# Smaller first context pieces, key squares read from PSUM, a key ring of 13, half projection tiles beside the first scores

### Which function is being tuned?

```python
kv = concatenate([context, latents])              # 2048 + 128 rows = 17 tiles of 128
q  = rms_norm(latents @ Wq, q_norm_w)             # 32 heads of 128
k  = rms_norm(kv @ Wk, k_norm_w); v = kv @ Wv     # 8 groups of 128
scores = q k^T / sqrt(128)                        # 4 heads share one group's k and v
out = softmax(scores) @ v
x = x + out @ Wo                                  # latents = layernorm(x)
x = x + mamba2(layernorm(x))
x = x + linear_lora(layernorm(x))
```

### What does the change do?

- The context comes in nine pieces: two of 128 columns, then seven of 256. The load of `x` follows piece 1 and those of Wq and the norm weights follow piece 4 (before: ahead of piece 0, and after piece 1). The layernorm of `x`, its transposes and the first query projection stand one or two tiles later.
- `key_squares` takes one operand from the PSUM bank and the other from the copy. A bank is written again only after `k_ms_ok`, the squares, where it was `v_ok`, the copy.
- The key ring has 13 slots and runs on over the groups.
- In stage `g = -1` seven projection tiles are done as halves (6 matmuls), one half behind each of 14 score tiles, and three more between the scores and the first weighted values; group 0 then has none at its first two tiles.
- `res_odd` goes, and with it its final addition; all heads are added to `res`.
- In the last group GpSimd adds 8 exponentials (was 11) and VectorE 7 additions (was 4), all behind its last `shifted`; the reciprocal of the sums comes after `o_lo`.

```diff
...
 SW = HPG * Q
-HALF = 256
-HALVES = CTX // HALF
+PIECES = [(0, 128), (128, 256)] + [(n, n + 256) for n in range(256, CTX, 256)]
 KT_BATCH = 4
...
 KT_SLOTS = 2 * KT_BATCH + 1
-KRAW_SLOTS = 2 * KT_BATCH + 1
+KRAW_SLOTS = 13
 SUMS = TILES - 1
-POOL_SUMS_LAST = 11
+POOL_SUMS_LAST = 8
 RMS_EPS = 1e-6
...
         res = sb("res", [P, DM])
-        res_odd = sb("res_odd", [P, DM])
         xn = sb("xn", [P, DM])
...
         small_in = sem("small_in")
-        ctx_in = [sem(f"ctx_in{n}") for n in range(HALVES)]
+        ctx_in = [sem(f"ctx_in{n}") for n in range(len(PIECES))]
         wkv_in = sem("wkv_in")
...
         def key_slot(n):
-            return 2 * TILES + n % TILES % KRAW_SLOTS
-
-        def kraw_tile_before(n):
-
-            g, j = divmod(n, TILES)
-            if j >= KRAW_SLOTS:
-                return n - KRAW_SLOTS
-            if g == 0:
-                return -1
-            return (g - 1) * TILES + max(t for t in range(TILES) if t % KRAW_SLOTS == j)
+            return 2 * TILES + n % KRAW_SLOTS
...
         def kraw_batches_before(n):
-            before = kraw_tile_before(n)
-            return batch_of(before) + 1 if before >= 0 else 0
+            return batch_of(n - KRAW_SLOTS) + 1 if n >= KRAW_SLOTS else 0
...
-            if g == -1 and j in (5, 6, 7, 9, 11, 13):
-                return [TILES + (5, 6, 7, 9, 11, 13).index(j)]
+            if g == -1:
+                return [TILES + j // 2] if j < 14 and j % 2 else []
+            if g == 0 and j < 2:
+                return []
             if 0 <= g < GROUPS - 1 and j <= 8:
...
             if g == -1:
-                return [TILES + 6, TILES + 7]
+                return [TILES + 7, TILES + 8, TILES + 9]
             return [(g + 2) * TILES + 7] if g < GROUPS - 2 else []
...
-        FIRST_WQ_STEPS = (1, 2, 3, 4)
+        FIRST_WQ_STEPS = (4, 5, 6, 7)
...
             by_chunk = pe_in[:, :, :].rearrange("p t n -> p (t n)").rearrange("p (c n) -> p c n", c=DC)
-            return by_chunk[:, :, n * HALF:(n + 1) * HALF]
+            return by_chunk[:, :, slice(*PIECES[n])]
...
             load(wkv_raw, wkv[0], wkv_in)
-            for n in range(HALVES):
-                if n == 0:
+            for n, (first, end) in enumerate(PIECES):
+                sp.dma_start(staged(n), ctx_t[:, :, first:end]).then_inc(ctx_in[n], 16)
+                if n == 1:
                     sp.dma_start(res[:, :], x).then_inc(x_in, 16)
-                sp.dma_start(staged(n), ctx_t[:, :, n * HALF:(n + 1) * HALF]).then_inc(ctx_in[n], 16)
-                if n == 1:
+                if n == 4:
                     load(wx_raw, wq[0], wx_in)
...
             key_roots(1)
+            for half in range(2):
+                kv_weights_lo(1, half)
+            key_roots(2)
             for k in range(4):
                 lo_quarter(wq_hi_ok, 1, k, wq_hi, wq_lo, wq_ok)
-            key_roots(2)
-            for half in range(2):
-                kv_weights_lo(1, half)
             for B in (3, 4):
...
                     act.wait_ge(k_tp, kraw_batches_before(n))
-                    act.wait_ge(k_ms_ok, kraw_tile_before(n) + 1)
+                    act.wait_ge(k_ms_ok, n - KRAW_SLOTS + 1)
                 if g >= 2:
...
                 elif j == 0:
-                    act.wait_ge(ctx_lo_ok, HALVES)
+                    act.wait_ge(ctx_lo_ok, len(PIECES))
                 nc.scalar.activation(pe_in[:, j, :], score_bank(n)[:, :], ACT.Copy, scale=k_rs[g % 2][:, j:j + 1])\
...
                 act.wait_ge(ctx_in[n], 16)
-                hi_part(kv_hi[:, :, n * HALF:(n + 1) * HALF], staged(n), ctx_hi_ok)
+                hi_part(kv_hi[:, :, slice(*PIECES[n])], staged(n), ctx_hi_ok)
...
             kv_weights_hi(0)
-            context_hi(0)
-            context_hi(1)
+            for n in range(3):
+                context_hi(n)
             for j in range(TILES):
...
                     keys_hi((j - 6) // 4)
-                if j == 7:
+                if j == 9:
                     queries_squares(0)
-                if j == 9:
+                if j == 11:
                     queries_normed(0)
+                if j == 14:
+                    queries_hi(0)
                 keys_values_out(j)
-                if j % 2 == 0 and j // 2 + 2 < HALVES:
-                    context_hi(j // 2 + 2)
-                if j == 3:
+                if j % 2 == 0 and j // 2 + 3 < len(PIECES):
+                    context_hi(j // 2 + 3)
+                if j == 5:
                     act.wait_ge(ln_tp, 1)
...
                     hi_quarter(0, FIRST_WQ_STEPS.index(j), wq_hi, wq_hi_ok, 0)
-                if j == 12:
-                    queries_hi(0)
-                if 11 <= j < 15:
-                    hi_quarter(1, j - 11, wq_hi, wq_hi_ok, wx_loads_before_wq(1))
-                if j == 15:
+                if j == 10:
                     kv_weights_hi(1)
+                if 13 <= j < 17:
+                    hi_quarter(1, j - 13, wq_hi, wq_hi_ok, wx_loads_before_wq(1))
...
                         scores_out((g + 1) * TILES + j)
-                for n in kv_at(g, TILES - 1) + kv_between(g)[:1]:
+                for n in kv_at(g, TILES - 1) + kv_between(g)[:2]:
                     keys_values_out(n)
...
                     exps(g + 1, 0)
-                for n in kv_between(g)[1:]:
+                for n in kv_between(g)[2:]:
                     keys_values_out(n)
...
-            def layernorm(n):
+            def layernorm_statistics():
                 link(nc.vector.bn_stats(stats[:, :], res[:, :]))
...
                 nc.vector.tensor_scalar(mv[:, 1:2], mv[:, 1:2], LN_EPS, None, ALU.add).then_inc(ln_var, 1)
+
+            def layernorm_rows(n):
                 dve.wait_ge(ln_rs, n)
...
                 g, j = divmod(n, TILES)
-                key = kvn[:, key_slot(n), :]
+                key, from_bank = kvn[:, key_slot(n), :], kv_bank(n)[:, HD:2 * HD]
                 dve.wait_ge(v_ok, n + 1)
...
                     dve.wait_ge(k_ms_ok, n)
-                nc.vector.scalar_tensor_tensor(out=junk[:, :], in0=key, scalar=1.0 / HD, in1=key, op0=ALU.mult, op1=ALU.mult,
+                nc.vector.scalar_tensor_tensor(out=junk[:, :], in0=from_bank, scalar=1.0 / HD, in1=key, op0=ALU.mult, op1=ALU.mult,
                                                accum_out=k_ms[g % 2][:, j:j + 1]).then_inc(k_ms_ok, 1)
...
-                to = (res, res_odd)[h % 2]
                 dve.wait_ge(wo_done, g * HPG + h + 1)
-                dve.wait_ge(res_ok, g * HPG + h)
+                dve.wait_ge(res_ok, g * HPG + h + 1)
                 if h == 0:
                     dve.wait_ge(inv_ok, g + 1)
-                nc.vector.scalar_tensor_tensor(out=to[:, :], in0=wo_bank(g, h)[:, :], scalar=inv_sum[:, h:h + 1],
-                                               in1=to[:, :], op0=ALU.mult, op1=ALU.add).then_inc(res_ok, 1)
+                nc.vector.scalar_tensor_tensor(out=res[:, :], in0=wo_bank(g, h)[:, :], scalar=inv_sum[:, h:h + 1],
+                                               in1=res[:, :], op0=ALU.mult, op1=ALU.add).then_inc(res_ok, 1)
...
             dve.sem_inc(res_ok, 1)
-            link(nc.vector.memset(res_odd[:, :], 0.0))
             def context_lo(n):
-                s = slice(n * HALF, (n + 1) * HALF)
+                s = slice(*PIECES[n])
                 dve.wait_ge(ctx_hi_ok, n + 1)
...
             lo_part(wkv_lo[0][:, :, :], wkv_raw[:, :, :], wkv_hi[0][:, :, :], wkv_ok)
-            context_lo(0)
-            context_lo(1)
-            dve.wait_ge(x_in, 16)
-            dve.wait_ge(const_ok, 5)
-            layernorm(1)
+            for n in range(3):
+                context_lo(n)
             for j in range(TILES):
...
                 key_squares(j)
-                if j % 2 == 0 and j // 2 + 2 < HALVES:
-                    context_lo(j // 2 + 2)
-                if j == 3:
+                if j % 2 == 0 and j // 2 + 3 < len(PIECES):
+                    context_lo(j // 2 + 3)
+                if j == 1:
+                    dve.wait_ge(x_in, 16)
+                    layernorm_statistics()
+                if j == 2:
+                    dve.wait_ge(const_ok, 5)
+                    layernorm_rows(1)
+                if j == 5:
                     dve.wait_ge(xt_hi_ok, 1)
...
                             xt_lo_ok)
-                if j == 7:
+                if j == 8:
                     dve.wait_ge(small_in, 32)
...
                                             ALU.mult, ALU.mult).then_inc(qkw_ok, 1)
-                if j == 13:
+                if j == 14:
                     dve.wait_ge(qkw_ok, 1)
...
                         keys_lo(B)
-                    if last and POOL_SUMS_LAST + 2 <= j + 1 < TILES:
-                        exps_summed(j + 1)
                     if more2 and j == query_step(g) + 7:
                         queries_lo(g + 2)
-                    if g >= 0 and j == TILES - 1:
+                    if last and j == TILES - 4:
```

(54 more changed lines are left out.)

### What does the profiler show before the change?

The page is one execution under the profiler, slowest core; times in us unless marked ns, Lnnn a source line. Parts: engine busy times, 40 slices in busy tenths (PEclk is TensorE's granted clock), DMA queues, the critical chain, the costliest instruction groups (busy, mean ns, idle before and its releaser), DMA issues.

```text
span 662.5 us, 11156 instructions
## 1 busy us (share of the span) xinstructions
PE 639.5 (97%) x3710; PEld 511.3 (77%) x3710; DVE 436.2 (66%) x895; ACT 400.2 (60%) x813; POOL 400.5 (60%) x385
## 2 busy tenths in 40 slices
PE   7998899999999999999999999999988999999997
PEld 6887687888788778878887887788644898888753
DVE  4765685586658567755866585677776689656632
ACT  4666577556746664775567466746753489777630
POOL 0561287557837782875478377837946269986530
PEclk9999999999999999999999999999998999999999
DMA  8520011102010210101020101101570586467100
GB/s 291 190 97 1 1 64 33 64 1 97 17 47 2 96 64 1 65 33 64 0 96 13 52 3 64 64 1 65 203 305 0 214 315 248 154 252 268 43 1 16
DMA packets 13977, 59.73 MB, mean 90 GB/s; under 512 B 2096, under 2 KB 6576, under 8 KB 8032
## 3 DMA queue, kind: packets, MB, share of 16 engines
q1 hardware_dynamic: 13920, 59.01, 24.2%
HBM read 58.75 MB, written 0.26 MB: 89 GB/s over the span
## 4 chain that ended last, share of the span: by engine, by line
PE 77%; DVE 10%; ACT 4%; issue 3%; POOL 3%; DMA 1%; SPq 1%; DVEq 0%; POOLq 0%; ACTq 0%
PE bank L1202 16%; PE bank L1204 15%; PE bank L1203 15%; PE bank L1304 15%; PE bank L1393 4%; PE bank L1435 3%; DVE cacc L1119 2%; POOL xn L566 2%; PE bank L1264 2%; DVE pe_in L975 2%; DVE top L959 2%; PE bank L1498 2%; DMA pe_in<-in_ctx_t 1%; PE bank L1317 1%; ACT cacc L833 1%
## 5 line engine op out<-in xcount | busy, mean ns | idle before, releaser
L718 ACT ACTIVATE pe_in<-bank,k_rs 128x512 f32<-128x512 f32 x136 | 93.9, 690 | 123.9 <-DVE top L959 111.1
L566 POOL TENSOR_TENSOR xn<-xn,pe_in 128x512 f32<-128x512 f32 x115 | 149.2, 1297 | 20.1 <-ACT pe_in L724 15.3
L1202 PE MATMUL bank<-wkv_hi,kv_hi 128*128 128x256 f32 x544 | 155.3, 285 | 4.0 <-DVE kv_lo L916 2.6
L1204 PE MATMUL bank<-wkv_hi,kv_lo 128*128 128x256 f32 x544 | 153.8, 283 | 0.0
L1203 PE MATMUL bank<-wkv_lo,kv_hi 128*128 128x256 f32 x544 | 153.5, 282 | 0.0
L932 DVE SCALAR_TENSOR_TENSOR junk<-kvn 128x128 bf16<-128x128 f32 x136 | 82.3, 605 | 88.2 <-ACT kvn L679 87.9
L1304 PE MATMUL bank<-pe_in,kvn 128*128 128x512 f32 x272 | 138.1, 597 | 0.4
L959 DVE SCALAR_TENSOR_TENSOR top<-bank,k_rs,top 128x512 f32<-128x512 f32 x128 | 95.8, 748 | 35.0 <-PE bank L1204 33.6
L1202 PEld LDWEIGHTS bank<-wkv_hi,kv_hi 128*128 128x128 f32 x544 | 103.2, 190 | 9.0 <-ACT kvn L679 2.9
L1203 PEld LDWEIGHTS bank<-wkv_lo,kv_hi 128*128 128x128 f32 x544 | 103.2, 190 | 4.6
L1204 PEld LDWEIGHTS bank<-wkv_hi,kv_lo 128*128 128x128 f32 x544 | 103.3, 190 | 0.0
(11 more groups left out here) (174 smaller groups left out, 1103.3 us busy)
## 6 DMA issues: line engine op xcount, KB each, us to landing
w_in<-in_w_xbc SPq DMA_DIRECT2D x12, 1024.0 KB, 7.1
wx_raw<-in_wq SPq DMA_DIRECT2D x8, 1024.0 KB, 4.8
wx_raw<-in_wo SPq DMA_DIRECT2D x8, 1024.0 KB, 4.7
w_in<-in_w_gate SPq DMA_DIRECT2D x8, 1024.0 KB, 6.0
w_in<-in_w_out SPq DMA_DIRECT2D x8, 1024.0 KB, 4.8
wkv_raw<-in_wkv SPq DMA_DIRECT2D x8, 512.0 KB, 3.2
pe_in<-in_ctx_t SPq DMA_DIRECT2D x8, 512.0 KB, 9.4
gate<-in_norm_w SPq DMA_DIRECT2D x1, 2048.0 KB, 7.6
```

Of the source, the lines that this page charges most:

```text
L566: nc.gpsimd.tensor_tensor(xn[:, :], before, pe_in[:, j, :], ALU.add).then_inc(sum_ok, 1)
L718: nc.scalar.activation(pe_in[:, j, :], score_bank(n)[:, :], ACT.Copy, scale=k_rs[g % 2][:, j:j + 1])\
L1202: nc.tensor.matmul(dst, a_hi, b_hi, start=start, stop=False)
L1204: return nc.tensor.matmul(dst, a_lo, b_hi, start=False, stop=stop)
```

### How long did it take before?

| | before |
|---|---|
| median of 3 runs | 668.17 us (666.50 to 668.28) |
| profiled execution, its own time | 664.25 us |
| its span | 662.5 us |
| PE (TensorE) busy | 639.5 us, 97% |
| DVE (VectorE) / ACT (ScalarE) / POOL (GpSimd) busy | 436.2 / 400.2 / 400.5 us |
| PE busy from 0 to 80 us | 68.24 us |
| PE busy from 120 to 460 us | 339.72 of 340 us |
| granted PE clock, 500 to 520 us | 0.83 (1.00 in the stretches before it) |
| key squares, L932 on DVE, 136 of them | 605 ns each with the read of the accumulator; without it 274 min, 294 median, 1420 max |
| one projection tile on PE (12 matmuls) | 1.43 us (79.47 to 80.90 us) |
| running maximum, L959 on DVE | 748 ns |

### What happened to the run time?

Faster: a run takes 0.58% less time than it did.

| | before | after |
|---|---|---|
| median, 20 runs each | 665.16 us (663.83 to 669.39) | 661.98 us (659.03 to 665.84) |
| ratio of the times, 95% interval | | 0.9942 (0.9927 to 0.9957) |
| profiled execution, its own time | 664.25 us | 662.05 us |
| its span | 662.5 us | 660.3 us |
| VectorE busy | 436.2 us | 394.3 us |

The kernel is faster by 0.58%, which is 3.9 us; the two medians differ by 3.2 us. The pair of profiled executions differs by only 2.2 us: that of before lies at the low end of its runs, so the traces explain 2.2 us of the gain. From 0 to 80 us TensorE is busy for 68.85 us before (not the 68.24 us given earlier) and for 68.92 us after.

What follows compares the result with a forecast made beforehand. The prediction took TensorE to bound the kernel, with gains only in its idle time at both ends of attention. Start -2.3, first scores -2.7 and end -2.1 us sum to -7.1 us: 661.2 us, range 657.0 to 665.5 us.

Steps and rivals of the forecast that it cites:

- TensorE full in the middle: From 120 to 460 us TensorE is busy for 339.72 of 340 us, so nothing is to be won there.
- key squares with one operand from PSUM worth nothing there: Squares from PSUM should free VectorE of much of their 605 ns, but win no time from 120 to 460 us.
- The rival: Longer hold on projection banks: 0.1 us for each of 119 later tiles, 12 us, time 673 us; chance of slower 0.06.
- The start, -2.3 us: At the start of attention, a smaller first piece without x ahead and Wq behind piece 4 save 2.3 us.
- the two named waits: TensorE's waits at the start, 1.49 us for the first low part and 1.42 us for a copy, should go.
- the first kind: At the start, banks held until squares queued behind a 1.23 us low part give some of the gain back.
- The first scores, -2.7 us: In the first scores, fillers cover TensorE's idle 1.36 and 2.48 us, the three last scores staying bare: -2.7 us.
- the two named means: In the first scores, 0.7 us half tiles cover VectorE's 0.75 us maximum; whole tiles cover the transposes of the maxima.
- The end, -2.1 us: In the last group, earlier row sums, a later reciprocal and no final addition together save 2.1 us.
- The reciprocal behind the low part: In the last group, the low part ahead of the reciprocal wins 0.8 us of the projections' 0.90 us wait.
- The seven additions of VectorE: In the last group GpSimd ends 4.5 us earlier, VectorE's additions last until about 507 us: about 0.6 us won.
- The removed addition of 0.69 us: At the end of attention the final addition, 0.69 us, goes whole.

### Why the direction was right and the size about twice too large

The forecast was -7.1 us; the ratio of 0.9942 is -3.9 us. The main cause of the gain is less waiting of TensorE in two places. In the stage of the first scores 1.3 to 1.4 us went: from the first score to the row sums of group 6 it took 441.49 us before and 440.15 us after. At the end of the last group 0.8 us went by the schedule, 2.0 us in the profiled pair of executions (664.25 and 662.05 us). The start, counted at -2.3 us, gave nothing. The time itself, 661.98 us, came within 0.8 us of the forecast 661.2 us by luck: the forecast was counted from 668.17 us, the median of three runs, and 20 runs of the kernel before gave 665.16 us.

**TensorE full in the middle, key squares with one operand from PSUM worth nothing there: right.** VectorE's squares fell from 605 to 290 ns each and its busy time by 42 us. With all squares put back to two SBUF operands (578 ns) the kernel took 0.9938 of the time before, and from the first score to group 6's row sums 440.10 us, against 440.15 with them from PSUM. The rival, that a projection bank held until its squares costs 0.1 us for each later tile, didn't occur in the middle: TensorE was busy for 339.72 of 340 us from 120 to 460 us with the longer hold, as before.

**The start, -2.3 us: wrong, nothing came.** The first tile did start 2.30 us earlier (7.27 against 9.57 us). But the first score began at 43.20 and, in a second kernel with the same start, at 42.02 us, against 42.06, 41.70 and 43.35 us in three kernels with the old one. The step that failed is that removing the two named waits (1.49 us for the first low part, 1.42 us for a copy) shortens the start. New waits came: 3.1 us for squares, of which 1.95 us behind context low parts and 1.13 us behind a late copy, and 1.76 us for the last low part of Wq, whose four steps end two tiles ahead of the query projection, where it was three. The forecast had named the first kind and priced it too low, at 0.6 us, and missed the second. After the first tile TensorE's waits sum to 5.1 us in the kernel after (0.43 + 1.52 + 0.30 + 1.76 + 1.13) and 2.8 us before (1.42 + 1.10 + 0.23). With the old pieces, loads and steps put back and the squares still from PSUM there was no wait for squares, 32.09 us passed from the first tile to the first score (32.49 us before, 35.93 and 34.82 us with the new start), and the kernel took 0.9940 of the time before. With group 0's squares read from the copy in the new start it was 33.95 us and 0.9945. With Wq one step earlier besides, a new wait of 1.94 us for the layernorm's rows appeared, and it was 34.53 us. So most of what the earlier first tile won is lost without the hold of the bank too, and the hold takes more. Whether the new order of the helper engines' work loses it, or the later pieces simply arrive no earlier, is open.

**The first scores, -2.7 us: half the size, -1.34 us, by one of the two named means.** With the old order of the first scores put back alone, the stretch took 1.41 us more and the kernel 0.9971 of the time before. Five kernels with the new order took 440.07 to 440.15 us from the first score to the row sums of group 6, three with the old one 441.49 to 443.16 us. The forecast gave the half tiles the waits of the scores for their banks; this step failed, for they stayed (3.0 us before, 3.1 us after). What was won is 1.4 us at the transposes of the maxima, where a whole tile now stands ahead of them, and 0.4 us at a key batch. That whole tiles cover the transposes of the maxima was right. In the trace all five waits that stayed come from VectorE's order: its maximum stands behind the squares of the tile just projected (three times, VectorE idle for 1.03 us) or behind a key batch's low part (twice, 1.24 us), so a filler on TensorE doesn't reach them. This was read from the trace, and no kernel with another order on VectorE was run.

**The end, -2.1 us: the sum right for the profiled pair by luck, two of its three terms not.** With the end alone put on the kernel before, and the clock low at the same place, the stretch from the row sums of group 6 to the transposes took 0.79 us less, not 2.1. The reciprocal behind the low part gave 0.75 us, as forecast (0.8). The seven additions of VectorE replaced GpSimd as what ends last (in the kernel after GpSimd ended at 503.83 us and VectorE at 509.17, forecast about 507). They ended 24.18 us behind the row sums of group 6, where GpSimd had ended 24.15 us behind them, so the forecast's 0.6 us came to nothing: the last row sums began 0.08 us later. The removed addition of 0.69 us gave 0.1 us there, since TensorE's 16 clock-keeping matmuls (4.16 us) then ended last. The remaining 1.2 us of the pair's 2.03 go with the place of the low clock: the projections ran at 0.43 us per matmul before and 0.23 us after, while the handover of group 6 to 7 ran at the lower level instead.

The timed gain, 3.9 us (2.9 to 4.9), is above the 2.2 us of the profiled pair. Part of the difference is the clock of whole runs. In 23 of 50 runs of the kernel before the mean granted clock was 0.990 or lower (667.6 us on average), in 3 of 20 of the kernel after (664.9 us); at 0.992 or higher the two took 664.7 and 661.8 us, 2.9 us apart. Of the seven kernels with the new end, that after among them, 12 of 78 runs had the lower clock, and each had it in a fifth of its runs or fewer. So the new end goes with rarer long stretches of low clock and may be worth more in the time than the 0.8 us of its trace; the end alone on the kernel before took 0.9967 of the time (0.9932 to 1.0002). The old order of the first scores can lose time by the clock too: in one of three traces with it the clock fell behind the 1.72 us wait for the maxima, and that stage took 37.30 us where it took 35.75 us in the other two. Which gap of TensorE makes a long stretch of low clock rarer was not tested. What stays open besides is the last 0.7 us between 2.9 and 2.2, less than the 1.2 us by which the first score varied between two kernels with the same start.

### What carries over to other kernels?

Before pricing work that is to fill a wait, trace the wait to what stands ahead of its releaser in that engine's queue; where the releaser is late for its own reasons, the filler covers nothing. An earlier first result is worth nothing until the next two or three resources in line are shown to keep up. Compare single traces by stretches between fixed points, and look at the granted clock of each stretch before giving a difference to the schedule. Take the time before from as many runs as the time after: here three runs put it 3 us too high.

### What did the runs show of the hardware?

- VectorE and GpSimd slow each other by the operands' place. The squares with two SBUF operands took 274 ns at least and 605 ns in the mean, up to 1420 ns; with one from PSUM 290 ns in the mean and 294 ns at most. With two SBUF operands they took 0.30 us each from 60 to 80 us, where GpSimd was nearly idle, and 0.63 us from 84 to 460 us, where it was busy. GpSimd's 128x1 root took 1.62 us beside a VectorE subtraction of two SBUF tiles (1.22 us) and 0.55 us without one. The Trainium skill, "SBUF — State Buffer", section "Who interferes with whom", says that a VectorE instruction with two SBUF inputs contends with a GpSimd one that reads SBUF, and one with at most one doesn't, outside the two-port modes; the squares of these traces agree.
- In all eight traces the granted clock was low for the equal of 3.4 to 3.5 us of full clock between 480 and 520 us, in one piece or two, at the handover from group 6 to 7, at the last projections, or at both. Two of them had it low at one more place: from 10 to 20 us, in and behind a wait of 4.17 us, and from 70 to 80 us, behind one of 1.72 us. The last stretch of attention took 34.4 us where it fell wholly at the handover, 35.1 us where it was split, and 35.65 us where it fell wholly at the projections, with the same code there. So the same loss of clock cost 1.2 us more at the projections than at the handover; why isn't shown.
- Matmuls that only keep the clock up run in order like all others, and at the lower level they take longer: 4.16 us against 3.74 us for the same 16, and in the kernel with the end alone they were what ended last.
